# Linear attention on one core: TensorE issues the next block's scores and the state's update earlier

**Profiler page.** The page is one execution under the profiler, slowest core; times in us unless marked ns, Lnnn a source line. Parts: engine busy times, 40 slices in busy tenths (PEclk is TensorE's granted clock), DMA queues, the critical chain, the costliest instruction groups (busy, mean ns, idle before and its releaser), DMA issues. The chain is left out here.

```text
span 1901.4 us, 35600 instructions
## 1 busy us (share of the span) xinstructions
PE 1785.4 (94%) x12908; PEld 1288.3 (68%) x12908; DVE 1245.6 (66%) x1890; ACT 936.0 (49%) x1615; POOL 1243.5 (65%) x814
## 2 busy tenths in 40 slices
PE   5999798999999999999999988999977999998998
PEld 4888444555555555555555556677756999998998
DVE  6676566667676676767767647788855666665343
ACT  5876344435344443434444325343314567775554
POOL 4563598979888897988889734655652654435433
PEclk8999899999999999999999999999989999999999
DMA  4333202123221322221232122323246234323222
GB/s 151 111 128 121 107 39 84 57 83 113 79 79 44 101 67 78 90 60 75 68 99 69 45 69 76 88 79 105 80 136 212 46 85 90 90 46 80 45 46 40
DMA packets 88731, 159.74 MB, mean 84 GB/s; under 512 B 13173, under 2 KB 62325, under 8 KB 85229
## 3 DMA queue, kind: packets, MB, share of 16 engines
q1 hardware_dynamic: 71736, 122.45, 20.3%
q0 software_dynamic: 14752, 18.96, 5.9%
q10 hardware_dynamic: 2112, 16.60, 2.3%
HBM read 79.50 MB, written 44.65 MB: 65 GB/s over the span
## 5 line engine op out<-in xcount | busy, mean ns | idle before, releaser
L1226 ACT ACTIVATE a_pr<-a_pT 128x1024 f32<-128x1024 f32 x256 | 262.6, 1026 | 423.4 <-PE a_pT L962 423.4
L1082 DVE TENSOR_REDUCE a_row_max<-a_pG 128x2 f32<-128x1024 f32 x256 | 311.8, 1220 | 91.8 <-PE a_pG L932 91.6
L1261 POOL TENSOR_TENSOR a_total<-a_total,a_pr 128x1024 f32<-128x1024 f32 x128 | 311.2, 2431 | 45.7 <-ACT a_pr L1226 41.4
L2377 DVE TENSOR_TENSOR c_h_lo<-c_h,c_h_hi 128x256 fp32r<-128x256 f32 x288 | 152.1, 534 | 178.4 <-ACT c_h_hi L2332 173.4
L975 PE MATMUL a_pA<-a_pr,a_v 128*64 128x512 f32 x1024 | 247.7, 605 | 0.0
L2332 ACT ACTIVATE c_h<-c_pU,c_b_c 128x256 f32<-128x256 f32 x288 | 141.3, 491 | 167.5 <-PE c_pU L105 166.0
L1261 POOL TENSOR_TENSOR a_total<-a_pr 128x1024 f32<-128x1024 f32 x64 | 169.0, 2640 | 77.9 <-ACT a_pr L1226 77.8
L1242 POOL TENSOR_TENSOR a_by_cos<-a_by_cos,a_swapped 128x1024 f32<-128x1024 f32 x64 | 152.1, 2376 | 9.3 <-DMA a_swapped<-a_by_sin 9.3
L1249 POOL TENSOR_TENSOR a_qk_lo<-a_by_cos,a_qk_hi 128x1024 fp32r<-128x1024 f32 x64 | 153.6, 2400 | 2.3 <-ACT a_qk_hi L1195 2.3
L2430 POOL DMA_INDIRECT out_x<-c_y,c_ids x72 | 118.6, 1647 | 40.9 <-DVE c_y L2393 27.6
L975 PEld LDWEIGHTS a_pA<-a_pr,a_v 128*64 128x64 f32 x1024 | 62.1, 136 | 119.8 <-issue 108.2
(11 more groups left out here) (308 smaller groups left out, 4779.6 us busy)
## 6 DMA issues: line engine op xcount, KB each, us to landing
a_swapped<-a_by_sin SPq DMA_DIRECT2D x128, 256.0 KB, 2.4
a_inv_by_head<-mid_inverses SPq DMA_DIRECT2D x30, 512.0 KB, 6.7
c_raw<-in_weights ACTq DMA_DIRECT2D x5, 2048.0 KB, 8.4
c_x_t<-mid_rows SPq DMA_DIRECT2D x36, 272.0 KB, 2.8
mid_latents<-f_c_parts SPq DMA_DIRECT2D x8, 1024.0 KB, 4.8
first_latents<-mid_latents SPq DMA_DIRECT2D x8, 1024.0 KB, 8.7
f_x_t<-in_x SPq DMA_DIRECT2D x8, 512.0 KB, 3.9
mid_part<-f_out SPq DMA_DIRECT2D x16, 256.0 KB, 2.1
```

The lines of the kernel that those rows point to most:

```text
L1082: nc.vector.reduce_max(row_max[:, u % 2, :, t], pair[:], AX.X).then_inc(read, 1)
L1226: nc.scalar.activation(pr[:, n % RP, :, :], pT[:], ACT.Exp, scale=SCALE).then_inc(exp_done, 1)
L1261: nc.gpsimd.tensor_tensor(total[:, u % RT, :, :], before, pr[:, n % RP, :, :], ALU.add).then_inc(summed, 1)
L2377: nc.vector.tensor_tensor(h_lo[:, m % RH, :], h[:, m % RH, :], h_hi[:, m % RH, :], ALU.subtract).then_inc(h_lo_done[m % RH], 1)
```

**Old kernel.**

| what | value |
| --- | --- |
| median of 3 runs | 1911.13 us (1908.94 to 1911.17) |
| the profiled execution: its time, its span | 1902.98 us, 1901.4 us |
| TensorE matmuls (PE) busy in the span | 1785.4 us, 94% |
| VectorE (DVE), ScalarE (ACT), GpSimd (POOL) | 66%, 49%, 65% |
| mean granted clock of TensorE | 0.979 |
| TensorE idle before `scores`, stretch 1100 to 1500 us | 5.2 us |
| the same before `weigh`, `from_state`, `update_state` | 2.3, 7.8, 0.0 us |

**Reference program.**

```python
q = jax.nn.elu(q) + 1.0
k = jax.nn.elu(k) + 1.0
kv = jnp.einsum('blhd,blhe->blhde', k, v)
kv_cumsum = jnp.cumsum(kv, axis=1)
k_cumsum = jnp.cumsum(k, axis=1)
out = jnp.einsum('blhd,blhde->blhe', q, kv_cumsum)
normalizer = jnp.clip(jnp.einsum('blhd,blhd->blh', q, k_cumsum), 1e-6, None)
out = out / normalizer[..., None]
out = out.reshape(b, l, HIDDEN)
return out @ Wo.T
```

**Patch.**

`scores` of the next block is issued before `weigh` of this block, across the border between sequences too, and the first `scores` of all stands before the loop. `update_state` is issued before `from_state`. Nothing is changed on the other engines, and no product, buffer or wait is added or taken away.

```diff
                 pe.wait_ge(loaded, 16 * LATER)
+                scores(0, 0)
                 for b in range(B):
                     for t in range(NT):
-                        scores(b, t)
+                        if t < NT - 1:
+                            update_state(b, t)
                         if t >= 1:
                             from_state(b, t)
-                        if t < NT - 1:
-                            update_state(b, t)
                         if b + 1 < B:
                             make(b + 1, t)
                         if t == rank_at(b):
@@
                             turn(0)
                             turn(1)
+                        if NT * b + t + 1 < NT * B:
+                            scores(b + (t + 1) // NT, (t + 1) % NT)
                         weigh(b, t)
                         for i in outs_at(b, t):
                             project_out(b - 1, i)
```

**Effect.** The kernel needs nearly the same time, 0.24% more.

The changed kernel takes 1916.37 us (median of 33 runs, 1912.18 to 1923.99) where the kernel before takes 1911.28 us on the same chips (33 runs, 1905.66 to 1919.99). The ratio is 1.0024, 95% interval 1.0016 to 1.0033: about 4.6 us slower, 3.1 to 6.3. The prediction said 1918 us, slower; the time is inside its range. Its breakdown is another matter.

The account below looks back on a forecast made before the run. The prediction took TensorE as the bound, with only about 2 us of 40 idle to win. It summed 5 + 8.6 + 3 - 9 to about 7 us more, so 1918 us, with a range of 1906 to 1928 us.

Parts of the forecast that it names:

- TensorE is the bound, so only its idle time can be won.: Stretch of one sequence: TensorE busy 37.98 of 40.00 us; no product removed, so only about 2 us idle can be won.
- The product with the state loses the scores as its filler; the update leaves 0.3 us bare in blocks 1 and 2, 16 times, 5 us.: Between weighing and product with the state: scores filled 1.08 us, the update 0.78; 0.3 us bare 16 times, 5 us lost.
- The step that failed: Blocks 1 and 2, before the product with the state: the update holds TensorE for 1268.30 - 1267.52 = 0.78 us.
- In block 3 all of 1.08 us is bare, 8 times, 8.6 us.: Block 3, before the product with the state: no update there, so 1.08 us stays bare 8 times, 8.6 us lost.
- Block 0's scores wait for the whole mask, 0.5 us on 6 sequences, 3 us.: Block 0: next scores wait for both halves of a 2.36 us mask, 0.5 us in each of 6 sequences, 3 us lost.
- Against it 9 us: Gains set against the losses: 2 us mask waits, 2 us in the last sequence, some 5 us of issue gaps.
- 2 of mask waits ended: At the weighings, whose mask the change wants to hide: about 2 us of mask waits end, a gain.
- 2 in the last sequence: Last sequence, where nothing is made for a next one: a gain of 2 us.
- 5 of issue gaps that may be absorbed: Gaps released by "issue": some 5 us may be absorbed, since the sequencer can run ahead while TensorE waits.
- its rival: Idle before scores is a late release the new order hides; earlier masks free VectorE: 8 us won, 1903 us; faster 0.2.
- Terms of 16.6 us: The forecast's losses together: 5 us in blocks 1 and 2, 8.6 us in block 3, 3 us at block 0's scores.

**Why the time came out as predicted, and the breakdown didn't.**

**The main cause.** The change costs 4.6 us (ratio 1.0024, 1.0016 to 1.0033) because the new order puts weighings to where GpSimd is issuing its scatters, and there TensorE's signal that the weighing is done reaches ScalarE late: by 4.4 us in the second sequence and by 9.8 us after the last weighing, against 2.0 and 3.3 us in the old order. Holding back only GpSimd's scatters, at those two places, took 10.3 us from the changed kernel and 4.6 us from the kernel before, and brought both to nearly the same time (0.9970 and 0.9976 of the kernel before). So the waits gave the new order 5.7 us more than the old (about 1.7 to 9.7 by the intervals), which has the size of the loss.

**"TensorE is the bound, so only its idle time can be won."** Right, and little was won. In a middle stretch at full clock TensorE was busy 37.98 of 40 us before and 35.66 after. The wait that the scores' move could take from the weighings was small and stayed: 2.3 us of idle before them, then 2.4.

**"The product with the state loses the scores as its filler; the update leaves 0.3 us bare in blocks 1 and 2, 16 times, 5 us."** Wrong. The state's update covers the copy: in those blocks of the middle sequences the product waits for nothing. The step that failed took 0.78 us, the time to the next start behind an update, for what an update gives. In front of the product with the state it gave 1.06 us (1265.63 to 1266.69), and the copy was done at 1266.36.

**"In block 3 all of 1.08 us is bare, 8 times, 8.6 us."** Right in kind. Where the signal is on time it is 0.8 to 0.9 us; where it is late, 1.86 to 2.82 us; 12.9 us in the eight sequences. The idle time before all products with the state rose from 7.8 to 16.9 us, 4.1 of it in one place of the second sequence. Moving the scores without the update, which leaves all products bare, made that 33.5 us and the kernel 29.4 us slower, so a filler is worth what the prediction thought, and more. But the idle time was no loss by itself: when the product was put behind the next sequence's operands, it fell to 0.9 us, 14.8 us appeared before the value products, and the kernel was still 2.7 us over before.

**"Block 0's scores wait for the whole mask, 0.5 us on 6 sequences, 3 us."** Right in kind, and half of what came: 1.04 us in each of the five middle sequences, 7.7 us in all with the rest. It stands where the kernel before had 5.2 us of gaps inside drawn-out scores, so 2.5 us more idle time in all.

**"Against it 9 us: 2 of mask waits ended, 2 in the last sequence, 5 of issue gaps that may be absorbed."** The first two didn't come: 2.3 us became 2.4, and the last sequence won 0.3 us (it is 1.4 us shorter, but 1.15 us of that is scores that now count with the sequence before). The 5 us had about the right size for another reason, the one that the prediction gave only to its rival (idle time at the scores is a late release that the new order hides). In the old order the copy was 1.4 to 1.7 us late after the weighings of blocks 0 and 1, and the scores behind them were drawn out: TensorE's busy time in the five middle sequences was 157.21 us and is 152.34 us for the same products. What the new waits took there, this gave back: 167.1 us became 168.2. For the whole kernel nothing like the rival's 8 us came, nor with the scatters held back: there the new order was 1.1 us better than the old with the same waits, within the noise.

**What the sum left out.** It took the loss from every sequence alike. The loss came in two places that no term named: the second sequence (32.7 to 37.4 us) and the end of the stage (26.8 to 30.4 us). Terms of 16.6 us, set against 9 (7.6, which the prediction gives as about 7), came near the measured 4.6 us by cancelling. That was luck, and the right number doesn't bear out the reasoning. The trace of the kernel before held the hint: copies that began 1.5 us after the weighing they waited for, some with "remote" as releaser.

**Open.** Why the signal is late. It is tied to the scatters by the experiments, but scatters running are not enough: with the last scatters held back, several of TensorE's signals came on time in the middle of the run. Nor is it clear whether the signals and the products that came one by one at the start of the last sequence are held up by the same thing. Holding the scatters back moved their transfers along with their issue, so the runs don't part the two. In the kernel before the two waits brought 4.6 us, but its trace, with the second sequence 1.9 us shorter and the end 1.2 us longer, doesn't say where. Part of the two excesses is the clock that fell after the standstill (0.95 to 0.86 in the second sequence, 0.84 to 0.72 at the end); the runs don't part the two.

**What to carry to other kernels.**

When an order of products is changed, don't only ask which engine now waits for which: look at when each completion signal falls, and what GpSimd issues at that time. In a trace, compare the start of the waiting instruction with the recorded end of the one it waits for; a difference well over the usual one marks such a place (products of one group that come one by one are another sign), and it can be tested by moving the scatters alone, with one wait. And a prediction that adds a loss per iteration should price the first and last iterations by themselves.

**What the runs showed of the hardware that was not expected.**

TensorE's signal can come long after the recorded end of its matmul. After the changed kernel's last weighing ScalarE's copy, which waits only for that, began 9.8 us after the recorded end, at 1430.99, when GpSimd's run of eight scatters and two transfers ended (1431.01). In the second sequence it began at 1195.36, 1.0 us after the last of four scatters (1193.38 + 0.96). Two orders of TensorE's products with the same scatters gave 3.3 and 9.8 us; in all four traces with the scores ahead in the last sequence and its scatters untouched it was 9.8 to 10.3 us, and in the three with the old order there 2.6 to 4.0 us, so it is no accident of one execution. With the scatters held back it was 0.1 us, three times out of three.

Products can be held up there as well, with no wait in the profile to explain it. Beside the eight scatters at the start of the last sequence the kernel before took 6.3 us for scores that take 1.15 us elsewhere, and the changed kernel 5.8 us for a weighing that takes 1.08 us. The gaps between the single products end on "issue".

The Trainium skill, page "Perfetto Trace Analysis", section "Tensor Engine Instruction (MATMUL, LD_WEIGHTS)", says that the profiler estimates a matmul's end from its size and does not observe the array, and that the signal is pushed only when PSUM has acknowledged the writes. The trace agrees as far as it goes: the recorded end and the signal are two different things here, usually about 0.1 us apart and at times 10 us. The same page, section "DMA Instruction — SWDGE (GPSIMD)", says that the recorded end of such a DMA is that of writing its descriptors, not of the transfer; a release 1.0 us after the last recorded end would fit a transfer still under way, but no run here shows that it is the transfer that holds the signal.

The granted clock went down where TensorE stood: 0.72 over the 30.4 us of the end of the stage in the change, with 12.4 us busy, and 0.91 over the 21.2 us with the last scatters held back, with 12.0 us busy. A standstill is paid twice, by itself and in matmuls at 1.2 GHz behind it: after 4.1 us of idle time in the second sequence, the product with the state took 1.94 us at a granted clock of 0.50, where it takes 1.08 us at 1.00.
